# Second attention: four PSUM banks for score tiles and one wide bank, in place of three and two

## The edit

The two numbers of banks become constants, and all indices, waits and semaphores follow them. The score tiles take turns in four banks, the wide uses all share one. The order of instructions on each engine stays.

```diff
+WIDES, SCORE_BANKS = 1, 4
...
-        wide = [st.ps(f"wide{b}") for b in range(2)]
-        s = [st.ps(f"s{b}") for b in range(3)]
+        wide = [st.ps(f"wide{b}") for b in range(WIDES)]
+        s = [st.ps(f"s{b}") for b in range(SCORE_BANKS)]
...
         def read(key):
-            return wide_free[use[key] % 2], use[key] // 2 + 1
+            return wide_free[use[key] % WIDES], use[key] // WIDES + 1
 
         def bank_of(key):
-            return wide[use[key] % 2]
+            return wide[use[key] % WIDES]
...
             def take(key):
-                if use[key] >= 2:
-                    pe.wait_ge(wide_free[use[key] % 2], use[key] // 2)
+                if use[key] >= WIDES:
+                    pe.wait_ge(wide_free[use[key] % WIDES], use[key] // WIDES)
                 return bank_of(key)
...
-                    if k >= 3:
-                        pe.wait_ge(s_free[k % 3], k // 3)
-                    last = pe.matmul(s[k % 3][:, 0:w], q_st[row:row + STACKED, p % 8, q * P:w],
+                    if k >= SCORE_BANKS:
+                        pe.wait_ge(s_free[k % SCORE_BANKS], k // SCORE_BANKS)
+                    last = pe.matmul(s[k % SCORE_BANKS][:, 0:w], q_st[row:row + STACKED, p % 8, q * P:w],
                                      k_st[row:row + STACKED, p % 8, 0:w], start=True, stop=True)
...
-                    dve.tensor_tensor_reduce(s[k % 3][:, 0:w], s[k % 3][:, 0:w], causal[:, S - w:S], 1.0, 3 * NEG,
-                                             ALU.add, ALU.max, top[:, p // 2 % 2, j, q:q + 1]).then_inc(s_free[k % 3], 1)
+                    dve.tensor_tensor_reduce(s[k % SCORE_BANKS][:, 0:w], s[k % SCORE_BANKS][:, 0:w], causal[:, S - w:S], 1.0, 3 * NEG,
+                                             ALU.add, ALU.max, top[:, p // 2 % 2, j, q:q + 1]).then_inc(s_free[k % SCORE_BANKS], 1)
...
```

More of the change, by code:

```diff
@@ L951, in causal_attention_loop @@
         wide_ready = st.sem("wide_ready")
-        wide_free = [st.sem(f"wide_free{b}") for b in range(2)]
+        wide_free = [st.sem(f"wide_free{b}") for b in range(WIDES)]
         s_ready = st.sem("s_ready")
-        s_free = [st.sem(f"s_free{b}") for b in range(3)]
+        s_free = [st.sem(f"s_free{b}") for b in range(SCORE_BANKS)]
         turned_ready = st.sem("turned_ready")
@@ L1181, in move_tops @@
                     act.wait_ge(rows_written, 16 * u)
-                copy(rows[:, :], bank_of(("top", u))[0:8, :]).then_inc(wide_free[use["top", u] % 2], 1)
+                copy(rows[:, :], bank_of(("top", u))[0:8, :]).then_inc(wide_free[use["top", u] % WIDES], 1)
             def move_out(u):
@@ L1200, in move_v @@
                 copy(v_ones[:, n % TB, :, 0:HD], bank_of(("v", n))[:, :].rearrange("p (h d) -> p h d", d=HD))\
-                    .then_inc(wide_free[use["v", n] % 2], 1)
+                    .then_inc(wide_free[use["v", n] % WIDES], 1)
             def move_heads(n):
@@ L1207, in move_heads @@
                 copy(oT[:, n % 2, :, :], bank_of(("heads", n))[:, :].rearrange("p (k c) -> p k c", k=KT))\
-                    .then_inc(wide_free[use["heads", n] % 2], 1)
+                    .then_inc(wide_free[use["heads", n] % WIDES], 1)
             for p in range(FIRST, LAST):
@@ L1299, in begin_rope @@
                 dve.stream_shuffle(roped[:, 1, :].bitcast(F32), bank_of(key)[:, :], [h ^ (HD // 2) for h in range(32)])\
-                   .then_inc(wide_free[use[key] % 2], 1)
+                   .then_inc(wide_free[use[key] % WIDES], 1)
                 dve.drain().then_inc(rope_begun, 1)
@@ L1312, in split_x @@
                 dve.tensor_tensor(x_lo[:, :, part], bank_of(("x", n))[:, :].rearrange("p (k c) -> p k c", k=KT),
-                                  x_hi[:, :, part].bitcast(F32), ALU.subtract).then_inc(wide_free[use["x", n] % 2], 1)
+                                  x_hi[:, :, part].bitcast(F32), ALU.subtract).then_inc(wide_free[use["x", n] % WIDES], 1)
             def out_rows(u):
@@ L1325, in out_rows @@
                                   v[:, :, :, 0:HD], recip[:, u % 2, :, :].unsqueeze(3).broadcast_to([P, TB, GH, HD]),
-                                  ALU.mult).then_inc(wide_free[use["out", u] % 2], 1)
+                                  ALU.mult).then_inc(wide_free[use["out", u] % WIDES], 1)
             def add_out(n):
@@ L1330, in add_out @@
                 dve.tensor_tensor(x[:, n, :], bank_of(("wo", n))[:, :], x[:, n, :], ALU.add)\
-                   .then_inc(wide_free[use["wo", n] % 2], 1)
+                   .then_inc(wide_free[use["wo", n] % WIDES], 1)
             for p in range(FIRST, LAST):
```

## What the kernel has to compute

```python
def _L1_attn_ref(x, wq, wk, wv, wo):          # x is the layer-normed input, 32 heads of 16
    q, k, v = (proj(wq), proj(wk), proj(wv))
    q = _apply_rope(q, sin, cos)
    k = _apply_rope(k, sin, cos)
    scores = jnp.einsum('bnth,bnsh->bnts', q, k) * (1.0 / math.sqrt(h))
    scores = jnp.where(causal, scores, -jnp.inf)
    attn = jax.nn.softmax(scores, axis=-1)
    out = jnp.einsum('bnts,bnsh->bnth', attn, v)
    ...
    return jnp.einsum('btc,dc->btd', out, wo)
x = x + _L1_attn_ref(_layernorm(x, axis=-1), ...)
```

## Baseline

| | |
|---|---|
| median of three runs | 2988.25 us |
| profiled execution, its own time | 2989.23 us |
| its span | 2987.5 us |
| mean granted TensorE clock over the span | 0.682 |
| TensorE matmuls busy over the span | 2063.6 us (69%) |
| VectorE / ScalarE / GpSimd busy | 1755.8 / 1321.0 / 1105.6 us |
| score tiles of the second attention, reduced on VectorE (L1281) | 512, 241.3 us busy, 516 ns each |
| the same tiles, made on TensorE (L1043) | 512, 149.3 us busy, 441 ns each |

### Profiler output for the unedited kernel

One profiled execution on the slowest core, in us unless ns is written; L12 is line 12 of the kernel. 1 busy time (PEld: TensorE's weight loads), 2 busy tenths in 40 slices (PEclk: granted clock), 3 DMA queues, 4 the chain that ended last, 5 costly groups with the idle time before them and its releaser, 6 DMA issues. The chain is left out here.

```text
span 2987.5 us, 35806 instructions
## 1 busy us (share of the span) xinstructions
PE 2063.6 (69%) x9194; PEld 1213.8 (41%) x9194; DVE 1755.8 (59%) x6288; ACT 1321.0 (44%) x3567; POOL 1105.6 (37%) x1198
## 2 busy tenths in 40 slices
PE   4657752576777667717677658576488978888767
PEld 3536631333333333303333236354254545445345
DVE  4354447877778777887877433544455454554353
ACT  1121118787777787817778211122033333333421
POOL 0002212677757675735757700000233233233100
PEclk9857755555556555655565578687677968878778
DMA  2021111111111111101110100101221222121011
GB/s 76 0 99 59 59 60 39 34 34 34 41 41 45 38 34 47 44 1 38 43 46 21 70 25 0 22 0 67 60 73 55 66 68 66 48 73 55 19 34 44
DMA packets 106093, 132.97 MB, mean 45 GB/s; under 512 B 45480, under 2 KB 45608, under 8 KB 104976
## 3 DMA queue, kind: packets, MB, share of 16 engines
q1 hardware_dynamic: 105872, 130.61, 14.9%
HBM read 90.28 MB, written 40.24 MB: 44 GB/s over the span
## 5 line engine op out<-in xcount | busy, mean ns | idle before, releaser
L2022 ACT ACTIVATE at0l_sgn<-at0l_rest,at0l_state 128x256 bf16<-128x256 f32 (+2 forms) x648 | 390.3, 607 | 29.9 <-DVE at0l_state L2176 16.1
L1936 PE MATMUL at0l_turned<-at0l_q_stack,at0l_k_stack 50*128 50x512 f32 (+3 forms) x512 | 284.4, 555 | 138.2 <-DVEq L2353 71.1
L1281 DVE CUSTOM_DVE_ANT_0 at1l_s<-at1l_s,at1l_causal 128x128 f32<-128x128 f32 (+3 forms) x512 | 241.3, 516 | 163.6 <-PE at1l_s L1043 158.2
L1917 PE MATMUL at0l_s<-at0l_k_new,at0l_q_new 48*128 48x128 f32 (+3 forms) x512 | 218.5, 600 | 164.5 <-DVE at0l_top L2131 145.6
L2022 ACT ACTIVATE at0l_sgn<-x,at0l_state 128x256 bf16<-128x256 f32 (+2 forms) x504 | 303.6, 606 | 39.2 <-DMA at0l_state<-at_guess_far 24.0
L1175 ACT ACTIVATE at1l_prob<-at1l_turned 128x512 f32<-128x512 f32 (+1 forms) x384 | 180.8, 523 | 258.7 <-PE at1l_turned L1057 258.0
L2036 ACT ACTIVATE at0l_prob<-at0l_turned 128x512 f32<-128x512 f32 (+1 forms) x384 | 183.7, 514 | 230.8 <-PE at0l_turned L1943 228.3
L2084 POOL TENSOR_TENSOR at0l_below<-at0l_rest,at0l_above 128x256 f32<-128x256 f32 (+2 forms) x216 | 195.0, 912 | 230.8 <-DVE at0l_above L2208 230.6
L2096 POOL TENSOR_SCALAR at0l_drop<-at0l_rest,at0l_thr 128x256 bf16<-128x256 f32 (+2 forms) x216 | 264.0, 1238 | 29.8 <-DVE at0l_thr L2235 29.8
L2214 DVE MAX8 at0l_next<-at0l_below 128x8 f32<-128x256 f32 (+2 forms) x384 | 211.2, 553 | 25.8 <-POOL at0l_below L2084 25.8
L2084 POOL TENSOR_TENSOR at0l_below<-x,at0l_above 128x256 f32<-128x256 f32 (+1 forms) x168 | 151.4, 912 | 200.5 <-DVE at0l_above L2208 200.3
(11 more groups left out here) (596 smaller groups left out, 4648.8 us busy)
## 6 DMA issues: line engine op xcount, KB each, us to landing
at1l_qk_far<-at1l_roped SPq DMA_DIRECT2D x32, 512.0 KB, 3.0
at0l_q_new<-at_qk_far SPq DMA_DIRECT2D x192, 64.0 KB, 2.2
at0l_q_stack<-at_qk_far SPq DMA_DIRECT2D x192, 64.0 KB
at1l_q_stack<-at1l_qk_far SPq DMA_DIRECT2D x192, 64.0 KB, 2.3
at1l_k_stack<-at1l_qk_far SPq DMA_DIRECT2D x192, 64.0 KB, 2.2
at_qk_far<-at0p_roped SPq DMA_DIRECT2D x20, 512.0 KB, 2.8
at0l_k_new<-at_qk_far SPq DMA_DIRECT2D x192, 32.0 KB, 1.8
at0l_k_stack<-at_qk_far SPq DMA_DIRECT2D x192, 32.0 KB
```

The lines of the kernel that those rows point to most:

```text
L1281: dve.tensor_tensor_reduce(s[k % 3][:, 0:w], s[k % 3][:, 0:w], causal[:, S - w:S], 1.0, 3 * NEG, ALU.add, ALU.max, top[:, p // 2 % 2, j, q ...
L1917: last = pe.matmul(s[b][:, 0:w], q_new[row:row + STACKED, 2 * (u % 2) + pair % 2, t * P:w], k_new[row:row + STACKED, u % 2, 0:w], start=Tr ...
L1936: pe.matmul(bank[:, at:at + (TB - key) * P], k_st[row:row + ROWS, u % 2, key * P:(key + 1) * P], q_st[row:row + ROWS, 2 * (u % 2) + pair % ...
L2022: act.activation(sgn[:, n % 3, 0:w], kept_scores(g, h, t), ACT.Sign, scale=-1.0, bias=state[g % 2][:, MID, col:col + 1], accum_out=signs[: ...
```

## On the chip

New time over old: 1.0113, so slower.

The changed kernel took 3027.54 us (median of four runs, 3021.08 to 3029.87) against 2993.7 us for the kernel before in the same comparison: a ratio of 1.0113, 95% interval [1.0085, 1.0141], which is 34 us more (25 to 42).

The account below looks back on a forecast made before the run. The stage was taken to run at TensorE's pace, with holes waiting for VectorE to free score banks. New holes of 49 us minus 32 us regained gave 17 us more, about 3005 us, 8 times in 10 between 2972 and 3036 us.

Parts of the forecast that it names:

- The cost of 49 us: Single wide bank, where two wide uses follow each other: each new hole lasts the reader's duration plus some 0.25 us; 49 us.
- behind input transposes: Input transposes on the one wide bank: ScalarE 0.60, VectorE 0.69 and the gaps, about 1.8 us, 8 times: 14 us.
- behind heads and output projections: Heads and output projections on the one wide bank: six hand-overs a batch at about 0.9 us, four batches: 22 us.
- behind v and in front of it: Projections of v: 8 hand-overs at 0.85 us, 8 more behind the q or k projection at 0.8 us: 13 us.
- That the steady steps lose nothing by one wide bank: Maxima and results in steady steps have other TensorE work between them, so sharing one wide bank costs nothing.
- The gain of 32 us: Fourth score bank: of 80.6 us in which TensorE waits for VectorE to free a score bank, 32 us come back.
- The first, 16 us: Long holes behind 32 q or k projections: each shrinks by about 0.5 us and isn't closed; 16 us.
- The second term: Shorter score-bank holes, some 0.5 us in each of the other 32 steps, should close: 16 us.
- The prediction's strongest way to end slower: Dense stretches: holes pull the clock from about 0.93 to 0.71, adding 40 us, for 3045 us; slower by over 1%: 0.27.
- The opposite rival: Steady steps: fewer score holes may lift the clock, returning most of 80.6 us, about 2960 us; faster by over 1%: 0.11.

## Looking back

### Why the prediction was near, and which step of it missed

The prediction was 3005 us, 17 us more than before, from a cost of 49 us for the single wide bank and a gain of 32 us from the fourth score bank. Measured were 34 us more (ratio 1.0113 [1.0085, 1.0141], 3027.54 us). That is inside the range of 2972 to 3036 us and on the side that was named, but at twice the size; a time within 1% was held likeliest, and the middle of the measurement lies just above that.

**The main cause of the outcome is the wide bank, not the score banks.** Where two wide uses stand side by side (input transposes, projections of v, transposed heads, output projections), TensorE must now wait for the reader of the first. With one wide bank and three score banks alone the kernel took 3053.2 us, 64 us more than before; with a second bank given back in just those places (and three score banks) it took 2991.47 us, ratio 0.9993 [0.9979, 1.0007]. The fourth score bank returns 30 of the 64 us, and 34 remain. When the changed kernel's clusters borrow an idle score bank as their second bank, it takes 2983.27 us, 44 us less.

**The cost of 49 us: right as a sum of holes.** The new waits of TensorE add up to 50.2 us in the trace of the changed kernel: behind input transposes 17.6 (forecast 14), behind heads and output projections 18.0 (forecast 22), behind v and in front of it 12.6 (forecast 13), and 2.0 elsewhere. Of these, 45.7 us fall inside the second attention's stage; the other 4.5 stand ahead of it, and it began only 0.86 us later. A hand-over was 0.69 to 0.78 us long through ScalarE and 0.88 through VectorE, against forecasts of 0.85 and 0.9. The input transposes cost more because their last reader now also delays the next step's result or maxima, 3.6 us, which the prediction hadn't seen. The Trainium skill's page "PSUM — Partial Sum Buffer", section "PSUM bank collisions raise a hardware error", says that TensorE's writes and another engine's reads of one bank must be kept apart. The kernel keeps them apart with its semaphores, and the trace shows it: the next transposes begin 0.14 us after the 0.60 us copy has ended. No run here let them overlap.

**That the steady steps lose nothing by one wide bank: right.** The kernel in which maxima, results and the q and k projections share one bank while clusters have a second ran at 0.9993 of before.

**The gain of 32 us: this step failed.** The trace has half of it, 15.8 us. The forecast had two terms. The first, 16 us, was that a long hole behind a q or k projection shrinks by 0.5 us and isn't closed. In the place looked at that is what happened: 1.77 us of hole became 0.18 + 0.81 + 0.27, and the stretch went from 3.85 to 3.40 us. Over the whole stage the holes behind these projections fell by 24.8 us (52.8 to 28.0), more than forecast. The second term, another 16 us, was that the short holes of the other steps close for good, and it was wrong: it had nothing for what TensorE would run into next. In all other places the waits for score banks fell by 20.3 us (27.6 to 7.3), but the other waits of the steps grew there by 29.3 us, so that these places lost 9.0 us.

Over the stage, waits for score banks fell by even more than forecast, 49.7 us, and 33.9 us came back: for the loads of k (+11.1) and of the rows of maxima (+9.1), for the exponentials (+8.8), for the split maxima (+4.9). With the cluster holes closed by a borrowed score bank the kernel was only 10 us under before (2983.27 us), with 33.2 us of such waits come back. So VectorE's lateness was not all that held these steps; TensorE, once earlier, ran into the next thing on the ring from scores to maxima to rows to exponentials. The traces show what ended each wait; no run made a later link of this ring faster.

Added up from the times of whole kernels, the account looks different: one wide bank alone cost 64 us, not 49, and a fourth score bank beside it gave back 30 us, close to the forecast 32. That closeness is luck. Of the 27.2 us by which the stage got shorter with the fourth bank, only 8.4 us were shorter waits, which is what the forecast counted; 19.3 us were shorter matmuls. And the 64 us hold slower matmuls (20.8 us in the profile) that the sum of 49 us had left out and named only as a rival.

**The clock.** The prediction's strongest way to end slower was that the holes lower TensorE's clock in the dense stretches, for 3045 us. The profiled run of the changed kernel doesn't show it over the stage (granted clock 0.79 against 0.78, matmuls busy 597.81 against 596.23 us), though that sum hides shifts. The part from 2655.70 to 2819.45 us had a clock of 0.85 and matmuls busy 131.18 us, where the same part before had 0.78 and 141.94 us; the last part, behind it, had 0.70 and 47.17 us against 0.81 and 40.13. One output projection of eight matmuls in that last part took 6.25 instead of 3.67 us, but the clock was already at 0.50 ahead of that cluster, and the kernel with the borrowed bank, without these holes, has such projections of 6.50 and 6.58 us too. The opposite rival, that fewer score holes lift the clock and return most of the 80.6 us, isn't borne out either: no kernel's stage was busy less than before.

With three score banks the matmuls in the stage were busy 20.8 us longer with all the cluster holes, 12.3 with those of heads and output projections alone and 10.4 with those of input and v alone, where the kernel without such holes had 1.0. In each, the longer waits (38.3, 18.1 and 22.3 us) and the longer matmuls add up to the growth of the stage (59.1, 30.2 and 32.7 us) within 0.2 us. So with three score banks and all the cluster holes about a third of the loss is slower matmuls (20.8 of 59.1 us). That the holes slow them is the likely reading, since the longer matmuls come and go with the holes in these four kernels; but the changed kernel has the same holes and only 1.6 us, so the holes alone don't settle it. The Trainium skill's page "TensorE: Matmul & The Clock Gate", section "What's actually happening", names two states of the clock, 1.2 and 2.4 GHz. The rows agree: of the 540 q, k and v projection matmuls of the stage before, 414 last 0.39 or 0.40 us and 75 last 0.63 us.

**Left open.** The fourth score bank is worth 30 us beside the cluster holes and 8 us without them (0.9993 to 0.9967). In the profiles its effect on TensorE's waits is nearly the same in both cases, 8.4 and 9.6 us; the rest is 19.3 us of shorter matmuls in the first case. Why the matmuls are shorter with four score banks beside the holes was not tested, and each profile is one execution; that of the changed kernel is its fastest, 6.5 us under its median.

### What to carry to other kernels

Count a bank's worth by where its uses stand, not by how many there are. Uses with other TensorE work between them share one bank for nothing; uses side by side pay most often the reader's whole duration plus 0.1 to 0.2 us each, 50 us here, and in the three kernels with three score banks the matmuls were slower besides. A pool can be split by place: a bank idle at that point of the order, here a score bank at the end of a step, can be lent out, which made this change 1.5% better and a gain. And a wait that falls by 50 us (here 16 us of it stayed) is a gain of 50 us only if nothing else in the same loop is due soon after; look at what each hole would run into next.

### What the runs showed of the hardware that was not expected

- Holes of 0.7 to 1.7 us in dense TensorE work went with 10 to 21 us longer matmuls in three kernels with three score banks (606.6 to 617.1 us for the same 3075 matmuls, against 596.2), though the mean granted clock of the stage moved by at most 0.01. In the changed kernel, with four score banks and the same holes, it was 1.6 us.
- In the changed kernel a transpose of four 128-column blocks took 0.63 us at a granted clock of 1.00 (from 2367.69 us) and 1.09 us at 0.50 (from 2856.61 us): transposes follow the clock as the other matmuls do.
